# A graph network kernel: the first norm's scale behind its projection, the symmetric matrix by one maximum, matrix products in two fp32r passes, one-hots without a pause

### What does this kernel compute?

```python
h = jnp.maximum(_layernorm(x), 0.0)          # (x - mean) / sqrt(var + eps), then relu
# layer 0
h = h @ W + b
adj = zeros(N, N); adj[row, col] = 1; adj[col, row] = 1
adj = adj + eye(N)
adj = adj / maximum(adj.sum(axis=1, keepdims=True), 1.0)
out = dw[0] * h; cur = h
for i in range(3):
    cur = adj @ cur
    out = out + dw[i + 1] * cur
x = x + relu(out)
# layer 1: attention of 8 heads over the edges; layer 2: mean over neighbours, two projections,
# norm over the nodes; layer 3: sum over neighbours weighted by edge_weight, one projection;
# each of them x = x + layer(relu(layernorm(x)))
```

### What does the change do?

The scale of the first layer norm is applied to the output of the projection instead of its input, so that the rows are only centred and clipped before they are transposed. The edge weights' three parts and the identity are made on GpSimd, the one-hots run on VectorE without a break, and the last chunk is cut in two. The symmetric matrix is the maximum of the marked counts (clipped at 1, plus the identity) and their transpose. Each fp32 product with it becomes two fp32r products with the high and the low part of the other operand. Transposed counts and degrees, and the scaling of several groups of source one-hots, are done later, and that of pairs 4 to 12 by the low part goes from ScalarE to VectorE. Of the three groups of warming matmuls at the start (6, 3 and 3) the second is gone and the third has two.

```diff
-    CHUNKS = [(0, 1), (1, 4), (4, 8), (8, 12), (12, 15), (15, PAIRS)]
+    CHUNKS = [(0, 1), (1, 4), (4, 8), (8, 12), (12, 15), (15, 16), (16, PAIRS)]
...
+            pool.wait_ge(S["ld_ew"], 16)
+            nc.gpsimd.tensor_copy(ew_part[:, 0, :], ew[:]).then_inc(S["pool_own"], 1)
+            pool.wait_ge(S["pool_own"], 2)
+            nc.gpsimd.tensor_tensor(ew_rest[:], ew[:], ew_part[:, 0, :], ALU.subtract).then_inc(S["pool_own"], 1)
+            pool.wait_ge(S["pool_own"], 3)
+            nc.gpsimd.tensor_copy(ew_part[:, 1, :], ew_rest[:]).then_inc(S["pool_own"], 1)
+            pool.wait_ge(S["pool_own"], 4)
+            nc.gpsimd.tensor_tensor(ew_lo32[:], ew_rest[:], ew_part[:, 1, :], ALU.subtract).then_inc(S["pool_own"], 1)
+            pool.wait_ge(S["pool_own"], 5)
+            nc.gpsimd.tensor_copy(ew_part[:, 2, :], ew_lo32[:]).then_inc(S["ew_ok"], 1)
...
+            for t, name in enumerate(("ln0_h_act", "ln0_h_dve")):
...
+                act.wait_ge(S["sum0_ok"], t + 1)
+                nc.scalar.mul(nmean0[:, t:t + 1], sum0[:, t:t + 1], -1.0 / D).then_inc(S["nmean0_ok"], 1)
+                act.wait_ge(S["nmean0_ok"], t + 1)
+                nc.scalar.activation(hs[0][:, t, :], xs[0][:, t, :], ACT.Relu, bias=nmean0[:, t:t + 1]).then_inc(S[name], 1)
+            for j in range(2):
+                act.wait_ge(S["h0T_pe"], j + 1)
+                nc.scalar.copy(h0T[:, 2 * j:2 * j + 2, :], halves(4 + j)).then_inc(S["h0T_ok"], 1)
+            act.wait_ge(S["h0T_pe"], 2)
...
-            for t, name in enumerate(("ln0_h_act", "ln0_h_dve")):
-                act.wait_ge(S["ln0_nmr"], t + 1)
-                nc.scalar.activation(hs[0][:, t, :], xs[0][:, t, :], ACT.Relu, bias=nmr[:, 0, t:t + 1],
-                                     scale=rs[:, 0, t:t + 1]).then_inc(S[name], 1)
...
-            act.wait_ge(S["hot_ok"], 8)
-            low_tiles(0, 3)
-            act.wait_ge(S["counts_pe"], 1)
...
+            act.wait_ge(S["hot_ok"], 6)
+            low_tiles(0, 2)
+            for t in range(NT):
+                act.wait_ge(S["d_ok"], t + 1)
+                nc.scalar.copy(cnt[:, t, :], bank[t][:, 0:N]).then_inc(S["cnt_act"], 1)
...
-                nc.scalar.activation(eye_w[j], eye[:], ACT.Copy, scale=dw_b[:, j:j + 1]).then_inc(S["eye_w_ok"], 1)
...
+            act.wait_ge(S["sym_ok"], NT)
+            act.wait_ge(S["dw3_lo"], 1)
+            for t in range(NT):
+                nc.scalar.activation(cube_part[1][:, t, :], sym[:, t, :].bitcast(F32), ACT.Copy, scale=dw3_part[1][:, t:t + 1].bitcast(F32)
+                                     ).then_inc(S["cube_lo"], 1)
             act.wait_ge(S["hot_ok"], 2 * len(CHUNKS))
-            low_tiles(3, 6)
+            low_tiles(2, 3)
+            for t in range(NT):
+                act.wait_ge(S["poly1_ok"], t + 1)
+                nc.scalar.copy(poly_part[0][:, t, :], poly1[:, t, :]).then_inc(S["poly1_hi"], 1)
+            low_tiles(3, 4)
...
-            low_tiles(6, 12)
...
             for c in range(len(CHUNKS)):
                 one_hot(dst_hot, 1, c)
                 one_hot(src_hot, 0, c)
-                if c == 0:
-                    dve.wait_ge(S["node1_ok"], 2)
-                    for t in range(NT):
-                        nc.vector.tensor_scalar(eye[:, t, :], node1[:], own_id[:, t:t + 1], None, ALU.is_equal).then_inc(S["eye_ok"], 1)
-                    dve.wait_ge(S["ld_ew"], 16)
-                    then(nc.vector.tensor_copy(ew_part[:, 0, :], ew[:]))
-                    then(nc.vector.tensor_tensor(ew_rest[:], ew[:], ew_part[:, 0, :], ALU.subtract))
-                    then(nc.vector.tensor_copy(ew_part[:, 1, :], ew_rest[:]))
-                    nc.vector.tensor_tensor(ew_lo32[:], ew_rest[:], ew_part[:, 1, :], ALU.subtract).then_inc(S["ew_ok"], 1)
-                if c == 2:
-                    dve.wait_ge(S["ln0_sd"], 1)
-                    then(nc.vector.reciprocal(rs[:, 0, :], sd[:, 0, :]))
-                    for t in range(NT):
-                        nc.vector.tensor_scalar(nmr[:, 0, t:t + 1], nmean0[:, t:t + 1], rs[:, 0, t:t + 1], None, ALU.mult
-                                                ).then_inc(S["ln0_nmr"], 1)
-            middle_part(0, 4)
-            middle_part(4, 8)
-            dve.wait_ge(S["counts_pe"], NT)
-            nc.vector.tensor_copy(cnt[:, 1, :], bank[1][:, 0:N]).then_inc(S["cnt_act"], 1)
...
-            dve.wait_ge(S["cntT_pe"], 1)
...
-            for t in range(NT):
-                nc.vector.tensor_tensor(sym[:, t, :], cnt[:, t, :], halves(3)[:, t, :], ALU.add).then_inc(S["cntT_ok"], 1)
-            for t in range(NT):
-                dve.wait_ge(S["cntT_ok"], t + 1)
-                nc.vector.scalar_tensor_tensor(out=sym[:, t, :], in0=sym[:, t, :], scalar=1.0, in1=eye[:, t, :], op0=ALU.min,
-                                               op1=ALU.add, accum_out=rsum[:, t:t + 1]).then_inc(S["sym_ok"], 1)
+            for t in range(NT):
+                dve.wait_ge(S["counts_pe"], t + 1)
+                dve.wait_ge(S["eye_ok"], 1)
+                nc.vector.scalar_tensor_tensor(out=marked[:, t, :], in0=bank[t][:, 0:N], scalar=1.0, in1=eye[:, t, :], op0=ALU.min,
+                                               op1=ALU.add).then_inc(S["d_ok"], 1)
+            dve.wait_ge(S["ln0_sd"], 1)
...
+            dve.wait_ge(S["dT_pe"], 1)
+            dve.wait_ge(S["d_ok"], NT)
+            for t in range(NT):
+                nc.vector.scalar_tensor_tensor(out=sym[:, t, :], in0=halves(3)[:, t, :], scalar=1.0, in1=marked[:, t, :], op0=ALU.mult,
+                                               op1=ALU.max, accum_out=rsum[:, t:t + 1]).then_inc(S["sym_ok"], 1)
...
-
-
-            dve.wait_ge(S["eye_w_ok"], 1)
-            for t in range(NT):
-                nc.vector.scalar_tensor_tensor(out=poly[0][:, t, :], in0=sym[:, t, :], scalar=dinv_w3[:, t:t + 1], in1=eye_w[2][:, t, :],
-                                               op0=ALU.mult, op1=ALU.add).then_inc(S["poly0_ok"], 1)
+            nc.vector.tensor_copy(dw3_part[0][:], dinv_w3[:]).then_inc(S["dw3_hi"], 1)
+            dve.wait_ge(S["dw3_hi"], 1)
+            nc.vector.tensor_tensor(dw3_part[1][:], dinv_w3[:], dw3_part[0][:].bitcast(F32), ALU.subtract).then_inc(S["dw3_lo"], 1)
+            for t in range(NT):
+                nc.vector.tensor_scalar(cube_part[0][:, t, :], sym[:, t, :].bitcast(F32), dw3_part[0][:, t:t + 1].bitcast(F32), None, ALU.mult
+                                        ).then_inc(S["cube_hi"], 1)
+            then(nc.vector.tensor_scalar(dinv_w2[:], dinv[:], dw_b[:, 2:3], None, ALU.mult))
+            dve.wait_ge(S["eyew_ok"], 1)
+            for t in range(NT):
+                nc.vector.scalar_tensor_tensor(out=linear[:, t, :], in0=sym[:, t, :].bitcast(F32), scalar=dinv_w2[:, t:t + 1], in1=eye_w1[:, t, :],
+                                               op0=ALU.mult, op1=ALU.add).then_inc(S["linear_ok"], 1)
             nc.vector.tensor_scalar(rsum_w0[:], rsum[:], dw_b[:, 0:1], None, ALU.mult).then_inc(S["y2s_ok"], 1)
-            for t in range(NT):
-                nc.vector.tensor_scalar(cnt_T[:, t, :], halves(3)[:, t, :], 1.0, 0.0, ALU.mult, ALU.add,
+            dve.wait_ge(S["prod1_pe"], 1)
+            for t in range(NT):
+                dve.wait_ge(S["linear_ok"], t + 1)
+                nc.vector.scalar_tensor_tensor(out=poly1[:, t, :], in0=halves(4)[:, t, :], scalar=dinv[:, t:t + 1], in1=linear[:, t, :],
+                                               op0=ALU.mult, op1=ALU.add).then_inc(S["poly1_ok"], 1)
+            for t in range(NT):
+                dve.wait_ge(S["poly1_hi"], t + 1)
+                nc.vector.tensor_tensor(poly_part[1][:, t, :], poly1[:, t, :], poly_part[0][:, t, :].bitcast(F32), ALU.subtract
+                                        ).then_inc(S["poly1_lo"], 1)
+            dve.wait_ge(S["hw_pe"], 1)
+            dve.wait_ge(S["rs0_ok"], 1)
+            nc.vector.scalar_tensor_tensor(out=hwb[:, 0, :], in0=bank[6][:], scalar=rs[:, 0, 0:1], in1=b0_b, op0=ALU.mult, op1=ALU.add
+                                           ).then_inc(S["hwb_ok"], 1)
+            dve.wait_ge(S["prod2_pe"], 1)
+            dve.wait_ge(S["y2s_ok"], 1)
+            for t in range(NT):
+                nc.vector.scalar_tensor_tensor(out=poly2[:, t, :], in0=eye[:, t, :], scalar=rsum_w0[:, t:t + 1], in1=halves(5)[:, t, :],
+                                               op0=ALU.mult, op1=ALU.add).then_inc(S["poly2_ok"], 1)
+            dve.wait_ge(S["hw_pe"], 2)
+            nc.vector.scalar_tensor_tensor(out=hwb[:, 1, :], in0=bank[7][:], scalar=rs[:, 0, 1:2], in1=b0_b, op0=ALU.mult, op1=ALU.add
+                                           ).then_inc(S["hwb_ok"], 1)
+            dve.wait_ge(S["ew_ok"], 1)
+            scaled_part(1, 0, 4)
+            high_part(0)
+            dve.wait_ge(S["cntT_pe"], 1)
+            for t in range(NT):
```

(174 more changed lines are left out.)

12 lines of the change are left out of this document (4 added, 8 removed).

### Where does the old version spend its time?

The page is one execution under the profiler, slowest core; times in us unless marked ns, Lnnn a source line. Parts: engine busy times, 40 slices in busy tenths (PEclk is TensorE's granted clock), DMA queues, the critical chain, the costliest instruction groups (busy, mean ns, idle before and its releaser), DMA issues.

```text
span 110.9 us, 1967 instructions
## 1 busy us (share of the span) xinstructions
PE 102.9 (93%) x729; PEld 82.9 (75%) x729; DVE 80.0 (72%) x201; ACT 66.6 (60%) x144; POOL 27.2 (25%) x26
## 2 busy tenths in 40 slices
PE   5969799989999999999799999999999999989990
PEld 2336585547449996777799998889999988869890
DVE  2899993698999363997968698994563859953241
ACT  4764068999928831499999605778934576422200
POOL 2000000049700000000044940179940019800000
PEclk9999999999999999999999999999999999999999
DMA  2999999500064000000000000000000000000014
GB/s 70 286 368 372 361 381 386 208 4 3 0 199 182 0 0 6 0 0 0 0 0 0 6 0 0 0 0 6 0 3 0 6 0 0 0 0 0 0 49 146
DMA packets 5001, 8.43 MB, mean 76 GB/s; under 512 B 1152, under 2 KB 1408, under 8 KB 4992
## 3 DMA queue, kind: packets, MB, share of 16 engines
q1 hardware_dynamic: 4704, 7.79, 20.2%
q10 hardware_dynamic: 288, 0.52, 1.3%
HBM read 7.79 MB, written 0.52 MB: 75 GB/s over the span
## 4 chain that ended last, share of the span: by engine, by line
PE 60%; DVE 25%; ACT 8%; issue 3%; DMA 2%; ACTq 0%; DVEq 0%
PE bank L785 15%; PE bank L851 5%; PE bank L990 5%; PE bank L998 5%; PE bank L1023 5%; PE bank L768 4%; PE bank L889 3%; DVE dst_hot L477 3%; DVE src_hot L477 3%; ACT w_l L366 3%; PE bank L817 3%; PE bank L958 3%; ACT w_l L374 2%; PE bank L806 2%; DVE h_low L471 2%
## 5 line engine op out<-in xcount | busy, mean ns | idle before, releaser
L246 POOL TENSOR_TENSOR w_low<-w_l,w_high 128x512 fp32r<-128x512 f32 x12 | 16.3, 1355 | 34.1 <-ACT w_high L343 22.4
L785 PE MATMUL bank<-src_w,dst_hot 128*128 128x256 bf16 x136 | 23.7, 275 | 0.0
L785 PE MATMUL bank<-src_hot,dst_hot 128*128 128x256 bf16 x68 | 18.7, 275 | 0.0
L302 ACT ACTIVATE src_w<-src_hot,ew_lo 128x256 bf16<-128x256 bf16 x34 | 15.1, 564 | 0.0
L785 PEld LDWEIGHTS bank<-src_w,dst_hot 128*128 128x128 bf16 x136 | 13.1, 96 | 2.2
L768 PE MATMUL bank<-dst_hot,src_hot 128*128 128x256 bf16 x68 | 9.1, 283 | 2.0 <-DVE src_hot L477 1.9
L768 PEld LDWEIGHTS bank<-dst_hot,src_hot 128*128 128x128 bf16 x68 | 6.4, 99 | 6.0 <-DVE src_hot L477 4.4
L366 ACT ACTIVATE w_l<-prod,tu 128x256 f32<-128x256 f32 x16 | 7.1, 495 | 2.1 <-DVE zmax L618 2.1
L251 POOL TENSOR_TENSOR mat_low<-cnt_mean,mat_high 128x512 fp32r<-128x512 f32 x1 | 1.3, 1283 | 27.0 <-ACT mat_high L399 27.0
L958 PE MATMUL bank<-wx,probs 128*128 128x65 f32 x64 | 7.8, 270 | 0.0
L785 PEld LDWEIGHTS bank<-src_hot,dst_hot 128*128 128x128 bf16 x68 | 7.0, 102 | 1.1
(11 more groups left out here) (188 smaller groups left out, 239.2 us busy)
## 6 DMA issues: line engine op xcount, KB each, us to landing
w_l<-in_w SPq DMA_DIRECT2D x1, 1024.0 KB, 8.2
w_l<-in_ws SPq DMA_DIRECT2D x1, 1024.0 KB, 12.0
probs<-in_ws_T SPq DMA_DIRECT2D x1, 1024.0 KB, 12.5
w_l2l<-in_wl_T SPq DMA_DIRECT2D x1, 1024.0 KB, 11.5
w_l<-in_w_T SPq DMA_DIRECT2D x1, 1024.0 KB, 13.4
w_l<-in_wr_T SPq DMA_DIRECT2D x1, 1024.0 KB, 5.3
rows_s<-in_rows SPq DMA_DIRECT2D x1, 794.0 KB, 9.7
x<-in_x ACTq DMA_DIRECT2D x2, 256.0 KB, 3.1
```

The costliest lines, as they stand in the source:

```text
L246: nc.gpsimd.tensor_tensor(w_part[1][:, k], raw[:, k], w_part[0][:, k].bitcast(F32), ALU.subtract).then_inc(S[low_ok], 1)
L302: last = nc.scalar.activation(src_w[2][:, g, :, i], src_hot[:, g, :, i], ACT.Copy, scale=ew_lo32[:, 2 * g + i:2 * g + i + 1])
L785: last = nc.tensor.matmul(halves(2)[:, half, :], dst_hot[:, e // 2, half * P:(half + 1) * P, e % 2], src_w[part][:, e // 2, :, e % 2], sta ...
```

### How long did it take before?

| what | value |
|---|---|
| time, median of 3 runs | 113.16 us (113.11 to 114.82) |
| the profiled execution's own time | 112.71 us |
| its span in the profile | 110.9 us |
| granted TensorE clock | 1.00 |
| TensorE (matmul) busy | 102.9 us, 93% |
| VectorE busy | 80.0 us, 72% |
| ScalarE busy | 66.6 us, 60% |
| GpSimd busy | 27.2 us, 25% |

### What happened to the run time?

Slower: a run takes 3.1% more time than it did.

| kernel | time, median | executions | profiled span |
|---|---|---|---|
| before | 113.13 us | 113.10 to 114.82 | 110.9 us |
| changed | 117.97 us | 116.46 to 119.53 | 117.3 us |
| changed, in a second job | 116.48 us | 116.33 to 119.28 | 114.3 us |

The changed kernel is slower: the ratio of the times is 1.0311, 95% interval 1.0294 to 1.0327.

A forecast was written before the change was run, and what follows sets the result against it. Up to the mix a chain between VectorE and TensorE was taken as the bound, with TensorE packed behind it. About 3.6 us won less 1.2 us for added scalings gave 2.4 us net: 110.7 us, range 108.7 to 112.9.

The forecast's parts named there:

- scalings among the heads: VectorE's scalings of pairs 4 to 12: three added among the heads, 3.6 us against idle time, about 1.2 us reaching the chain.
- That the mix would come 3.6 us earlier: At the mix, which ended at 33.31 us: the work removed or shortened ahead of it sums to about 3.6 us.
- one-hots without a break, no scale of the norm: Ahead of the mix on VectorE: 1.29 us of identity and weight parts and at least 0.33 us of norm's scale leave.
- the two passes: At the symmetric matrix's product: the 2.01 us fp32 product becomes two short passes; 0.5 us counted, with splitting needing two more steps.
- the scaling moved off the chain: Between hidden layer and polynomial: the 1.81 us scaling of one-hots goes behind the mix, winning about 1 us.
- That TensorE behind the mix is packed with products that need no waiting: Behind the mix: TensorE's products need no waiting, so an earlier mix moves what follows with it; no separate size.
- The fewer warming matmuls: At the start: fewer warming matmuls hold it up; part of the slower case at 115.6 us, not sized alone.
- the way to a slower end: Whole kernel at 115.6 us: splitting eats the products' gain, start held up, scalings cost over 3 us; slower by over 2%: 0.08.
- its three conditions: For 115.6 us: splitting eats the products' gain; fewer warming matmuls delay the start; added scalings at 1.81 us each obstruct the heads.

### Why was the prediction wrong?

The main cause of the slower time is a wait that the change puts behind the mix. TensorE's score products, the first work after the mix, now wait until VectorE has read the transposed counts, and VectorE does that only after two scalings of one-hots (1.70 and 2.12 us), which the change put there. TensorE idles for 1.68 us, and its clock then falls to 1.2 GHz, for 3.4 us in the traced execution at 116.5 us and for over 13 us in the traced one at 119.5 us. With the transposed counts in another bank, and no wait, the kernel took 112.91 us (median of four; the two at 112.0 us are at 0.988 of the time before), and the clock stayed up; with the wait kept but filled by matmuls of zeros the clock stayed up too and it took 114.24 us (median of four, from 113.2 to 115.2 us).

A second loss is in the account below. In some executions TensorE's first products run at half their rate (the same 12 matmuls take 2.76 us instead of 1.54 us), and all that follows comes 1.8 us later: a late start. The traced execution at 116.5 us has one, the traced one at 119.5 us doesn't.

The account of that execution at 116.5 us, as differences to the kernel before, from the rows of the traces. The heads are those of layer 1, the first masked score is VectorE's first step of them, and the third norm's low part is the last step of the norm behind them:

| part | us | read from |
|---|---|---|
| mix ends earlier, with an early start | -4.34 | 28.97 against 33.31 us |
| late start of TensorE at full rate | +1.81 | the mix ends at 30.78 instead of 28.97 us |
| moved work behind the mix, without the wait | +1.28 | mix's end to first masked score: 12.81 us without the wait, 11.53 us before |
| the wait alone | +1.16 | the same stretch with the wait filled: 13.97 us |
| clock at 1.2 GHz behind it | +1.60 | the same stretch as changed: 15.57 us |
| scalings among the heads | +1.90 | first masked score to the third norm's low part: 28.27 against 26.37 us |
| sum | +3.41 | spans 114.3 against 110.9 us |

The 1.28 us are VectorE's list again: without the wait it adds the mix to the layer's input only 3.15 us after the mix's end, where before it did so at once, so that TensorE stands 0.56 us for the second norm (0.73 us in all up to its transposition); most of the rest is the product that spreads the reciprocal degrees (0.44 us), which the change moved from ahead of the mix to behind that transposition.

In the execution with a span of 117.3 us the late start is absent and the clock's term is 6.39 us instead of 1.60 us (a stretch of 20.36 us); the sum is then 6.39 us, against 117.3 - 110.9 = 6.4 us.

Point by point:

- **That the mix would come 3.6 us earlier** was near: 4.3 us where the start is early, 2.5 us in the executions at 116.5 us. The parts were not as counted, so the sum is in part luck. Up to the end of the counts 1.6 us were counted (one-hots without a break, no scale of the norm) and 2.73 us were won; from there to the first product 0.5 us and 0.73 us; from the first to the second product, where the two passes (0.71 and 0.64 us for one of 2.01 us) stand, 0.5 us and 0.94 us. From the second product to the mix, where the prediction had the scaling moved off the chain for 1 us, only 0.09 us were won: the second projection still fills TensorE there. The parts don't match stage by stage exactly, as pieces of the projections were moved as well.
- **That TensorE behind the mix is packed with products that need no waiting, so that an earlier mix moves all that follows,** is the step that failed. It was true of the kernel before, where TensorE's next gap came at 52.7 us. The change gave the first of these products a wait for a read on VectorE, and put the read behind the moved scalings. The work taken off the chain ahead of the mix so came back on the chain behind it: 1.16 us for the wait, 1.60 us or more for the clock, and 1.28 us for the second norm that starts behind the same queue. The prediction priced the moved scalings among the heads alone and put those right behind the mix at nothing; the new wait stands in the diff and was not priced.
- **The clock** was not in the sum at all. TensorE was busy up to the mix, idle for 1.68 us, and granted 1.2 GHz from 1.5 us after it took up work again (0.5 us in the execution at 119.5 us). In the 18 executions of kernels with the rest of the change but no such wait, and the four in which it was filled, the mean clock was 0.997 to 1.00; in the eight of the changed kernel it was 0.942 to 0.985. This agrees with the Trainium skill, page "TensorE: Matmul & The Clock Gate", section "What's actually happening", which has two clock states set by how busy the engine has lately been.
- **The fewer warming matmuls** were named only in the way to a slower end. A late start costs 1.8 us. By the times alone six of twelve executions with the shorter warming (no wait, or a filled one) had one, and one to three of ten with the old warming put back; as the ten were run on another chip, that the warming is the reason is likely and not shown. The same page and section of the Trainium skill say that the number of slow matmuls at the start varies from run to run; the traces here agree, with the same 12 matmuls at 1.54 and 2.76 us.
- **The scalings among the heads** were forecast to cost 1.2 us and cost 1.9 us: with the three left out the stretch went back to 26.30 us. The mechanism was right and the size too small: one of the three added and the one that stood there before took 1.7 us and not 1.2 us, while GpSimd ran beside them (its splitting of the weights, four operations, took 6.41 us instead of 5.33 us in the kernel before). With the three left out, the one that stays took 1.22 us again, clear of GpSimd's work.
- **The way to a slower end, 115.6 us,** lies close to the measured 116.5 us by luck. The two passes did not eat the gain of the products, and the scalings among the heads cost 1.9 us and not over 3 us; the late start is the one of its three conditions that came in, and the wait with its clock isn't among them.

Open: why the clock stays low for 3.4 us in one execution and for over 13 us in another, and why after the same 1.68 us of idle time it fell in all eight executions of the changed kernel but only in two of four once the old warming was put back, in runs on another chip. These counts are read from the mean clock; the place of the fall was traced in two of the eight, and it was behind the gap in both. The kernel before, too, had a mean clock of 0.985 in 4 of 14 executions of one job (113.3 to 113.8 us); where it fell there was not traced.

### What carries over to other kernels?

When work is moved off the path ahead of a point, read what the engine's list holds behind that point: the moved work stands there ahead of something, and if another engine waits for that, the gain is lost again. A new wait in a diff is priced by the whole queue of the engine that must answer it, not by the one instruction that it names; here a spare bank took it away. A gap of TensorE between two dense stretches costs more than its length when the clock falls behind it, so look at the granted clock of the stretch behind every new gap.

### What was not expected of the hardware?

- A gap of 1.68 us in a stream of matmuls was followed by 3.4 us at 1.2 GHz in one traced execution and by over 13 us in another. In the execution with a span of 117.3 us the score products and weighings ahead of the second norm's transposition took 11.2 us (30.64 to 41.85), where the kernel before needed 6.2 us (33.15 to 39.32). In the changed kernel with more warming at the start, on another chip, the same gap passed without a fall in a traced execution of 113.49 us, so an execution with a gap is not to be judged by one trace.
- VectorE's bf16 scaling of 128x2048 took 1.21 us alone and 1.70 to 2.12 us while GpSimd ran fp32 subtractions, and GpSimd's four subtractions 6.41 to 7.03 us instead of 5.33 us. The Trainium skill, page "SBUF — State Buffer", section "SBUF: two separate sides", says that these two engines share a pair of ports which one instruction holds to its end; the trace agrees in that both are slower together, and in that a scaling which began at 59.10 us, 0.19 us ahead of a GpSimd subtraction, kept its 1.21 us while the subtraction took 2.17 us instead of 1.28 us.
